# Counting edges: who copies the turned blocks back, ScalarE or VectorE, behind the coded groups

## The edit

For groups below 92 nothing changes. From group 92 on VectorE's `put_down` does nothing any more, and ScalarE, after its copy of `across`, copies `down` too and signals `down_put` (where a piece has no lower block, it only signals).

```diff
@@ def add_and_turn, @block.vector @@
             def put_down(n):
-                for m, t, a, b in by_group.get(n, []):
+                for m, t, a, b in by_group.get(n, []) if n < DENSE_TYPED else []:
                     dve.wait_ge(turned, m + 1)
                     e = min(b, t)
                     if a < e:
@@ def add_and_turn, @block.scalar @@
                 for m, t, a, e in by_group.get(n, []):
                     act.wait_ge(turned, m + 1)
                     nc.scalar.copy(adj[:, t, a * P:e * P], across[:, 0:(e - a) * P]).then_inc(across_put, 1)
+
+                    if n >= DENSE_TYPED and a < min(e, t):
+                        nc.scalar.copy(adj[:, a:min(e, t), t * P:(t + 1) * P],
+                                       down[:, 0:(min(e, t) - a) * P].rearrange("p (j c) -> p j c", c=P))\
+                            .then_inc(down_put, 1)
+                    elif n >= DENSE_TYPED:
+                        act.sem_inc(down_put, 1)
```

## The program it belongs to

```python
    def _L0_gnn_ref(h_local, edge_list, num_nodes):
        ...
        row, col = (ei[0], ei[1])
        deg = jax.ops.segment_sum(jnp.ones_like(row, dtype=h_local.dtype), row, num_segments=N)
        deg_inv_sqrt = jnp.where(deg > 0, jax.lax.rsqrt(jnp.maximum(deg, 1.0)), 0.0)
        w = deg_inv_sqrt[row] * deg_inv_sqrt[col]

        def spmm(H):
            return jax.ops.segment_sum(w[:, None] * H[col], row, num_segments=N)
        H = h_local
        for _ in range(K):
            H = spmm(H)
        return H
    ...
    edge_index = jnp.stack([src, dst])
    x = _layernorm(x + _L0_gnn_ref(x, edge_index, 3125), axis=-1)
    x = _layernorm(x + _L1_gnn_ref(x, L1_gnn_W, L1_gnn_att, edge_index), axis=-1)
    x = _layernorm(x + _L2_gnn_ref(x, edge_index, edge_weight, L2_gnn_W_neigh, L2_gnn_W_self, L2_gnn_b_self), axis=-1)
    x = _layernorm(x + _L3_gnn_ref(x, L3_gnn_W_rel, L3_gnn_W_self_w, L3_gnn_W_self_b, edge_index, edge_type_8), axis=-1)
    return x
```

## Baseline

| | us |
|---|---|
| median of 3 runs (lowest, highest) | 3475.79 (3471.16, 3482.37) |
| profiled execution, its own time | 3474.21 |
| its span in the profile | 3472.5 |
| counting stage, first `count` matmul to last degree sum | about 68 to 457 |
| last type-code matmul starts | 207.0 |
| last `adj<-count` copy starts | 435.7 |
| VectorE busy over the whole span | 2076.8 (60%) |
| ScalarE busy over the whole span | 1685.3 (49%) |

### One profiled run, no edit

How to read it: one execution, slowest core, us unless ns; L and a number is a source line. 1 busy time by engine, 2 the same in 40 slices (tenths; PEclk the granted TensorE clock), 3 DMA queues, 4 the chain that set the end, 5 groups by cost and what they waited for, 6 DMA issues and landing times. The chain is left out here.

```text
span 3472.5 us, 55511 instructions
## 1 busy us (share of the span) xinstructions
PE 2264.7 (65%) x14928; PEld 1395.4 (40%) x14929; DVE 2076.8 (60%) x6820; ACT 1685.3 (49%) x2872; POOL 1767.7 (51%) x1828
## 2 busy tenths in 40 slices
PE   3988869986665364166044001899997588787768
PEld 1444445553243232033033001677776354444437
DVE  7999955556756566175387316788863544444423
ACT  4965579000387486278100002888874444444411
POOL 2000000000477777777777772677760777777750
PEclk9999979998999698598555555999996799999988
DMA  1100010032144233134142112111111222222211
GB/s 39 73 30 2 2 39 38 38 132 96 54 127 137 60 118 118 32 108 122 28 132 79 21 17 69 47 51 52 52 48 40 86 65 65 66 64 65 65 54 32
DMA packets 109225, 222.23 MB, mean 64 GB/s; under 512 B 32357, under 2 KB 69486, under 8 KB 109014
## 3 DMA queue, kind: packets, MB, share of 16 engines
q1 hardware_dynamic: 52374, 148.14, 12.2%
q0 software_dynamic: 56256, 71.55, 8.5%
q10 hardware_dynamic: 384, 0.00, 0.0%
HBM read 182.21 MB, written 37.35 MB: 63 GB/s over the span
## 5 line engine op out<-in xcount | busy, mean ns | idle before, releaser
L1338 POOL DMA_INDIRECT rows<-ranked_rows,where x800 | 770.4, 963 | 250.5 <-issue 239.9
L1775 POOL DMA_INDIRECT rows<-x,source x507 | 513.6, 1013 | 255.2 <-issue 248.2
L1424 DVE MAX8 found_in<-keys 128x8 f32<-128x768 f32 (+1 forms) x400 | 372.3, 986 | 329.1 <-PE keys L1560 321.8
L1560 PE MATMUL keys<-diagonal,marks 128*128 128x128 bf16 x2500 | 231.9, 247 | 396.2 <-POOL diagonal L1313 234.8
L1891 PE MATMUL product<-whole,x_part 128*128 128x512 bf16 x1725 | 415.8, 388 | 84.7 <-DVE x_part L806 43.5
L1791 ACT CAST whole<-weighted 128x1600 bf16<-128x1600 uint16 x184 | 276.6, 1524 | 370.0 <-DVE weighted L1804 370.0
L2008 POOL DMA_INDIRECT rows<-x,spot x351 | 334.2, 952 | 158.5 <-issue 102.5
L1560 PEld LDWEIGHTS keys<-diagonal,marks 128*128 128x128 bf16 x2500 | 174.4, 110 | 455.7 <-POOL diagonal L1313 236.1
L1001 PE MATMUL acc<-hop_parts,adj 128*128 128x384 bf16 x1875 | 315.7, 332 | 42.2 <-DVE hop_parts L806 25.8
L1891 PEld LDWEIGHTS product<-whole,x_part 128*128 128x128 bf16 x1725 | 170.7, 100 | 262.7 <-ACT whole L1791 48.9
L1584 ACT ACTIVATE below<-score,their_scores 128x1664 bf16<-128x1664 f32 (+1 forms) x150 | 242.9, 1620 | 58.9 <-PE rank L1548 58.8
(11 more groups left out here) (299 smaller groups left out, 4580.6 us busy)
## 6 DMA issues: line engine op xcount, KB each, us to landing
marks<-edge_marks SPq DMA_DIRECT2D x100, 800.0 KB, 4.4
edge_marks<-mark SPq DMA_DIRECT2D x25, 800.0 KB, 3.2
rows<-ranked_rows,where POOLq DMA_INDIRECT x800
type_codes<-code SPq DMA_DIRECT2D x23, 400.0 KB, 2.4
weighted<-type_codes SPq DMA_DIRECT2D x23, 400.0 KB, 3.1
rows<-x,source POOLq DMA_INDIRECT x507, 2.5
rows<-x,spot POOLq DMA_INDIRECT x351
score<-neighbour_scores SPq DMA_DIRECT2D x4, 832.0 KB, 5.3
```

The source lines that it names most:

```text
L1338: pool.indirect_dma_start(rows[:, h % 2, t, k, :], None, att.ranked[h], bass.IndirectOffsetOnAxis(ap=where[:, h, t, k:k + 1], axis=0))\
L1424: nc.vector.max(found_in[:, n % 2, p * TOPK:(p + 1) * TOPK], keys[p % 2][:, 0:(b - a) * P])\
L1560: ins = nc.tensor.matmul(keys[p % 2][:, (c - a) * P:(c - a + 1) * P], marks[:, n % RING, c, :], diagonal[:, h % 2, c, :].bitcast(BF16), st ...
L1775: pool.indirect_dma_start(rows[:, k % RING, c, :], None, x, bass.IndirectOffsetOnAxis(ap=cols["source"][:, n, c:c + 1], axis=0))\
```

## Timing with the edit

| | before, us | after, us |
|---|---|---|
| median | 3475.79 | 3560.63 (3555.72 to 3563.55) |
| profiled span | 3472.5 | 3553.9 |

A forecast was written before the change was run, and what follows sets the result against it. The prediction took the loop of turning a piece and copying it twice on ScalarE as the bound: about +34 us, some 4 off for overlap, +6 behind the last group. Predicted 3512 us, range 3488 to 3524.

The forecast's parts named there:

- TensorE may not turn the next piece until both copies are out: Counting stage from group 92: transposes wait for both ScalarE copies, so a full piece costs 2.25 us instead of 1.53.
- the sum: Counting stage: per-tile times over 3, 5, 5 and 2 tiles, about +34 us, some 4 off for overlap; last pieces +6.
- the ten bare pieces: Behind the last group: ten pieces turned and copied in a bare chain, copies one after the other, +6 us.
- VectorE sets the pace behind the coded groups: Behind group 92, before the change: VectorE busy 29.18 of 30 us, 1.66 us against a piece loop of 1.53.
- 54 full ones and 26 us: Ahead of the last group: 54 full down copies leave VectorE, up to 26 us if VectorE stays the bound.
- The 1.18 us for a group without a piece: Behind group 92: VectorE's need per group without pieces, about 1.18 us, estimated from its instruction counts.
- a tile with five pieces: Counting stage, a tile of 10.67 groups: 10.7 + 6.1 + 2.1 = 19 us after the change against 15.5 before.
- Nothing downstream gains: Stages behind the counting stage: claimed no gain there, and gave them no term in the forecast.
- The strongest way to the other side: Counting stage: piece loop overlaps, VectorE's 1.18 us per group limits; 26 off, 6 on, 3456 us; faster by over 0.3%: 0.07.

## Looking back

### Why the prediction was wrong

The prediction said slower, by 36 us; it was slower by 85. The stage that was changed was sized well, for a reason that was in part misread, and one step about the rest failed.

**The main cause of the measured outcome** is two independent losses. The larger, 53 of 85 us, is instruction fetch in a loop that the change does not touch: taking 64 instructions out of VectorE's stream moved its 290-instruction loop of the weighted sum (the third layer's edge sum) by half an 8 KB packet, and from then on part of the loop was fetched again at every turn. Shown by putting 64 idle instructions back: the weighted sum returned from 531.8 to 478.7 us and the changed kernel took 3511.0 us instead of 3560.6. Shown the other way by adding them to the kernel before: 478.7 became 530.7 us, and the whole went from 3479.3 to 3538.3 us (of which some 3.4 us are the added instructions themselves). The smaller, 33 us, is the second ScalarE copy in the counting stage.

**The step that TensorE may not turn the next piece until both copies are out, so that a full piece costs 2.25 us whatever VectorE does.** Right: 2.19 us in the trace, 1.53 before. For the stretch up to the last group the sum was +34 us, of which 4 were taken off for overlap with no row behind them; measured +27.4: by the starts of the count copies the 54 groups with a piece went from 1.51 to 1.99 us on average, together +26, and the 112 without one from 1.28 to 1.29. For the ten bare pieces behind it the sum had +6, measured +5.5: there a full piece took 2.69 us instead of 2.03, with a granted clock of 0.62 from 460 to 490 us and ScalarE idle 1.41 us of each. With a second pair of PSUM tiles, so that the transposes need not wait, the last count copy came 28 us sooner (437.0 instead of 465.1 us).

**The step that VectorE sets the pace behind the coded groups, with 1.66 us a piece just above a loop of 1.53 us.** Read from 29.18 busy us in 30, and too strong: the 1.53 us from copy to copy in that kernel was itself the pace of full pieces, so VectorE did not take 1.66. With the copies taken from VectorE and given to nobody a full piece still took 1.52 us, and the last count copy started where it had (436.0 against 435.7 us); VectorE's waits for a free one-hot buffer rose from 0.6 to 17.2 us instead. The copies taken from VectorE ahead of the last group, put at 54 full ones and 26 us, were 39 full and 13 shorter ones, 23 us. The 1.18 us for a group without a piece was off too: 1.28 in the trace. The forecast was hardly touched: for a tile with five pieces it had 15.5 us before and 19 after, and with the measured paces it is some 15 and 18 us (estimated), nearly the same step.

**The step "Nothing downstream gains", with no term for the stages behind.** This is the step that failed: it took the stages behind as unchanged because their code was. The sum lacked a term of +53 us for the place of the later loops in VectorE's instruction stream. From the rows of the kernel before it could not be sized, but it could be suspected: the change takes 64 instructions from one engine's stream and adds 64 to another's, and a loop of 290 lies behind. No range in that prediction had room for it.

**The strongest way to the other side: VectorE's 1.18 us per group stays the limit, 3456 us.** It did not come about, and the run without any lower copy shows that it could not: 3481 us even so.

The mechanism of the fetch, as far as the runs carry it: the packets of the instruction queue carry 8 KB, taken as 128 instructions of 64 bytes; 128 instructions more on VectorE made 113 packets out of 112 over the whole span. With 0, 32 and 128 idle instructions added to VectorE in the kernel before, the loop is not fetched again (8 packets in the stage); with 64 fewer, as in the changed kernel, or 64 more it is (69 packets, some five more at each of 12 jumps back). A loop of 290 instructions touches three blocks of 128 from 95 of its 128 possible places and four from the other 33. If four are too many, all five lengths agree. That four blocks is the limit is worked out from these five, not measured by itself. Much of the price is paid behind the jump: in one turn the first sum stood 3.41 us behind the matmul that it needs instead of 0.55. A turn took 33.6 to 33.8 us instead of 30.6 where the granted clock stayed 1.00, and 35.0 to 36.6 us in the eight turns in which it dropped to the lower level for 3.4 or 6.8 us. The kernel before has no such drop in these turns, nor has the changed kernel with its 64 instructions back, so the drops come with the fetch; they hold some 16 of the 53 us, estimated from these turns. The Trainium skill ("Runtime: NRT & Kernel Launch", section "Instruction fetch mechanics") says that a taken branch whose target isn't in the current window of fetched pages forces a DMA fetch before execution goes on; by that rule a jump back is free or dear by place, and the trace agrees, with the 3.41 us. The same section calls the blocks 16 KiB, 256 instructions. On this queue the packets carry 8 KB, and shifts of -64 and +64 both being slow while +32 and +128 are not fits blocks of 128: the measurement decides.

Open: the rest behind the weighted sum was 4.6 us shorter after the change. Over the eight kernels profiled it took 849.3 to 859.5 us, so this is within what that stretch varies by; the reason was not looked for.

### What to carry to other kernels

Count the instructions that a change adds to or takes from each engine, and look whether a loop of some hundred instructions lies behind: compare the packets of the instruction queues by stage, and if one has risen, pad the stream where the engine idles. A fixed difference in a stage that nobody touched can be a question of place, and 64 increments of a free semaphore answer it in one run; put where the engine does not idle long enough, they cost time themselves (3.4 us for 64 and 9.7 us for 128 in the kernel before). Before giving work to the less busy engine, find the loop of waits through single buffers that it would join: here 0.66 us a piece into such a loop cost 29 us, and taking work from the 97% busy engine gained none.

### What the runs showed of the hardware

- One place of a 290-instruction VectorE loop against another is worth 52 to 53 us over 12 jumps back; the trace names a long finished matmul as the releaser of the wait. Only the packets on the instruction queue, 69 against 8, give it away.
- The pauses at the jumps bring TensorE's granted clock down in eight of 12 turns, and these turns take 1.2 to 3.0 us more than those at 1.00.
- ScalarE's copies of 128 x 640 out of PSUM start every 0.58 to 0.59 us when none has to wait, while each row is 0.69 to 0.79 us long. A chain is summed from start to start.
- The same lower copy takes 0.698 us on ScalarE and 0.487 us on VectorE.
- A semaphore increment costs VectorE about 0.1 us, estimated from its idle time ahead of the copy of the degree sums: 5.54 us with 64 increments and 11.83 us with 128.
